# Earlier maxima in spare buffers, a spread LayerNorm and more middle taps on ScalarE in an eight-core attention and feed-forward kernel

### Which function is being tuned?

```python
def attn(inputs, key, value):
    g = gelu(einsum('bld,sd->bls', inputs, key))
    w = g / norm(g, axis=-1) * sqrt(4096)
    return einsum('bls,sv->blv', w, value)

def act_quant(x):                       # per token
    scale = 127.0 / clip(max(abs(x), axis=-1), 1e-05)
    return clip(round(x * scale), -128, 127) / scale

def ffn(x, w1, conv_w, conv_b, w2):     # bit_linear: act_quant(x) times ternary weights
    h = bit_linear(x, w1)               # 1024 -> 4096
    h = depthwise_conv1d(h, conv_w, conv_b)   # 3 taps along the tokens
    h = silu(h)
    return bit_linear(h, w2)            # 4096 -> 1024

x = layernorm(x + attn(x, key, value))
x = layernorm(x + ffn(x, w1, conv_w, conv_b, w2))
```

### Which lines change?

Four edits, all in the feed-forward part and at its start:

- In the first window the maxima go to two buffers of their own (`rm0`, `pm0`, in the place of a token tile that is free by then) and not to `runmax` and `pm`, which lie over other buffers that the last first LayerNorms use. Chunks 0 to 7 are reduced at c = 13 and 14, 8 to 11 at 16, 12 to 19 at 24 and 26, the other twelve after the loop.
- The steps of the last two first LayerNorms are interleaved, and from c = 18 on one per chunk is emitted and not two. In that window `m3` comes ahead of the value matmuls of its chunk. The broadcast of the first window's token scales (`s_prep_b`) is emitted one value pass later; that of the second window's comes after the loop.
- The middle tap goes to ScalarE, and its addition to GpSimd, in every second chunk and not in every third (15 of 32 and not 10, in windows 1 to 7). The last two chunks, and not only the last, have their taps added on VectorE.
- In windows 1 to 7 the second-layer matmuls are dealt out otherwise (19 steps and not 22 in the loop from c = 6 on, then 14 and 36 and not 20 and 32), and so are the last maxima.

The core of the diff:

```diff
+    rm0, pm0 = Z[:, 2048:2560], Z[:, 2560:3072]
...
-        s_prep_b(0, s_prep_a(0, ca[2]), ca[2])
+        return s_prep_a(0, ca[2])
...
     def tap_mid(c):
-        return win[0] > 0 and c % 3 == 1 and c < h32 - 2
+        return win[0] > 0 and c % 2 == 1 and c < h32 - 2
 
     def all_vector(c):
-        return c == h32 - 1
+        return c >= h32 - 2
...
-        eng, sem = ("vector", "ve") if all_vector(c0 + nc_ - 1) else ("gpsimd", "gp")
+        eng, sem = ("vector", "ve") if all_vector(c0) else ("gpsimd", "gp")
...
+    def join_max(w):
+        rm, p2 = (runmax, pm) if w else (rm0, pm0)
+        O("vector", lambda v: v.tensor_tensor(rm[:], p2[:], rm[:], ALU.max),
...
+            if i == nA - 1 and tt == 0:
+                s_prep_b(0, s0_ready, ca[2])
...
+            due.extend(two[0:1] + two[8:9] + two[1:8] + two[9:12] + [yq] + two[12:] + [yq])
...
+    def handover(c):
+
+        if c in (2, 5, 8, 11):
+            border_mm((c - 2) // 3)
+            if c == 2:
+                border_scales()
+        if c in (3, 6, 9, 12):
+            border_corr((c - 3) // 3)
+        if c == 4:
+            emit_yq(*pend_yq.pop(0))
+        if c in (13, 14):
+            part_max(0, 8, TA // 2 * (c - 13), TA // 2 * (c - 12), rm0)
+        if c == 16:
+            part_max(8, 4, 0, TA, pm0)
+            join_max(0)
+        if c in (24, 26):
+            part_max(12, 8, TA // 2 * (c - 24) // 2, TA // 2 * (c - 22) // 2, pm0)
+            if c == 26:
+                join_max(0)
+        if c >= 16:
+            step_due(2 if c < 18 else 1)
...
+            if c < 4:
+                take(mm, 8)
+            elif c >= 6 and c % 4 != 3:
+                take(mm, 1)
+            m3(w1, c)
             if first and c < 16:
                 values(2 * c)
                 values(2 * c + 1)
-            elif c < 4:
-                take(mm, 8)
-            elif c >= 6 and c % 8 != 7:
-                take(mm, 1)
-            m3(w1, c)
...
+            if first:
+                handover(c)
+            else:
+                if c in (12, 20, 28):
+                    part_max(c - 12, 8, 0, TA // 2, runmax if c == 12 else pm)
+                if c in (13, 21):
+                    part_max(c - 13, 8, TA // 2, TA, runmax if c == 13 else pm)
+                    if c > 13:
+                        join_max(w1)
...
-        part_max(24, 4, 0, TA, pm)
-        join_max()
-        take(mm, 20)
-        part_max(28, 2, 0, TA, pm)
-        join_max()
-        part_max(30, 2, 0, TA, pm)
-        join_max()
+        if first:
+
+            while due:
+                step_due()
...
+            s_prep_b(1, s_prep_a(1, diag), diag)
+            part_max(20, 8, 0, TA // 2, pm0)
+            part_max(20, 8, TA // 2, TA, pm0)
+            join_max(0)
+            part_max(28, 4, 0, TA, pm0)
+            join_max(0)
+        else:
+            part_max(16, 8, TA // 2, TA, pm)
+            join_max(w1)
+            part_max(24, 4, 0, TA, pm)
+            join_max(w1)
+            part_max(28, 4, 0, TA, pm)
+            join_max(w1)
```

More of the change, by code:

```diff
@@ L724, in silu @@
             :, c0 // 2:(c0 + nc_) // 2, 0:TA:TA - 1, :]
-        eng, sem = ("vector", "ve") if all_vector(c0 + nc_ - 1) else ("gpsimd", "gp")
+        eng, sem = ("vector", "ve") if all_vector(c0) else ("gpsimd", "gp")
         e_ok = O(eng, lambda g: g.tensor_tensor(
             edge, corr_w[:, w, c0 // 2:(c0 + nc_) // 2, :, :], edge, ALU.add),
-            W(add_tok[c0 + nc_ - 2], add_tok[c0 + nc_ - 1], hl_ok[c0 + nc_ - 1]), sem)
+            W(add_tok[c0 + nc_ - 1], hl_ok[c0 + nc_ - 1]), sem)
         silu_tok[c0 + nc_] = O("scalar", lambda s: s.activation(
@@ L736, in part_max @@
             apply_absolute_value=True),
-            W(silu_tok[c0 + nc_], yqb_free[0], fr["red"], fr["diag"], sc.cur("ve")), "ve")
-    def join_max():
-        O("vector", lambda v: v.tensor_tensor(runmax[:], pm[:], runmax[:], ALU.max),
+            W(silu_tok[c0 + nc_], yqb_free[0], z_free[2], fr["red"], fr["diag"], sc.cur("ve")), "ve")
+    def join_max(w):
+        rm, p2 = (runmax, pm) if w else (rm0, pm0)
+        O("vector", lambda v: v.tensor_tensor(rm[:], p2[:], rm[:], ALU.max),
           W(sc.cur("ve")), "ve")
     def finals_b(w, red_ok):
+        rm, dg = (runmax, diag) if w else (rm0, pm0)
         for c in range(nT):
             O("tensor", lambda t, c=c: t.transpose(
-                pDf[:, 128 * c:128 * (c + 1)], runmax[:, 128 * c:128 * (c + 1)], identf[:]),
-                W(red_ok, last["pD"]) if c == 0 else (), "pe" if c == nT - 1 else None)
+                pDf[:, 128 * c:128 * (c + 1)], rm[:, 128 * c:128 * (c + 1)], identf[:]),
+                W(red_ok, last["pD"], consts_ok) if c == 0 else (), "pe" if c == nT - 1 else None)
         fr["red"] = sc.cur("pe")
@@ L759, in finals_b @@
         s24_ok = sc.cur("ve")
-        d_ok = diag_of(s24[:], s24_ok, diag)
+        d_ok = diag_of(s24[:], s24_ok, dg)
         O("vector", lambda v, w=w: v.tensor_scalar(
@@ L766, in finals_c @@
     def finals_c(w, ready):
-        s2_ok[w] = rows_to_all(pDf[:], last["pD"], ready, diag)
+        s2_ok[w] = rows_to_all(pDf[:], last["pD"], ready, diag if w else pm0)
     NG = 8
@@ L944, in build_core @@
                     if i == nA - 1:
-                        ffn_setup()
+                        s0_ready = ffn_setup()
+            if i == nA - 1 and tt == 0:
+                s_prep_b(0, s0_ready, ca[2])
             if i == nA - 1 and tt == 1:
@@ L973, in values @@
             hc_free[k - 1] = hc_free[k] = fr["hq0"] = fr["hq1"] = sc.cur("pe")
+            two = []
             for tt in (2, 3):
@@ L976, in values @@
                 n = (nA - 1) * nT + tt
-                due.extend(ln1(n, tt, n % 3, pA[:, 512 * b0:512 * b0 + D],
-                               ((pA_free, b0), (pA_free, b0 + 1)), tiles[tt], rl2_ok))
-                due.append(lambda: emit_yq(*pend_yq.pop(0)))
+                two += ln1(n, tt, n % 3, pA[:, 512 * b0:512 * b0 + D],
+                           ((pA_free, b0), (pA_free, b0 + 1)), tiles[tt], rl2_ok)
+            yq = lambda: emit_yq(*pend_yq.pop(0))
+            due.extend(two[0:1] + two[8:9] + two[1:8] + two[9:12] + [yq] + two[12:] + [yq])
         elif k % 2 == 1:
@@ L1021, in build_core @@
                 silu(w1, c - 6, 4)
[L1022 to L1035, removed]
-                        join_max()
[L1037 to L1043, removed]
+            if first:
[7 more added lines that the diff above has]
+                        join_max(w1)
             if c % 2 == 1 and halves:
                 quant(w, 1, halves.pop(0))
-            if c == (25 if first else 7) and w1 + 1 < nW:
+            if c == 9 and not first and w1 + 1 < nW:
                 s_ready = s_prep_a(w1 + 1, diag)
-            if c == (26 if first else 10) and w1 + 1 < nW:
+            if c == 12 and not first and w1 + 1 < nW:
                 s_prep_b(w1 + 1, s_ready, diag)
-            if first and c >= 16:
-                step_due(2)
-            elif 2 <= c < 28:
+            if not first and 2 <= c < 28:
                 step_due()
@@ L1060, in build_core @@
             load_window(w1 + 1)
+        take(mm, 14)
         step_due()
-        part_max(24, 4, 0, TA, pm)
-        join_max()
-        take(mm, 20)
-        part_max(28, 2, 0, TA, pm)
-        join_max()
-        part_max(30, 2, 0, TA, pm)
-        join_max()
+        if first:
+            while due:
+                step_due()
+            scale_rows(T // 128 - nT + 1, T // 128)
+            yw_free[0], yw_free[1] = z_free[0], z_free[1]
+            fr["ct"] = yqb_free[1]
+            for n in range(2):
+                load_y(n)
+            s_prep_b(1, s_prep_a(1, diag), diag)
[11 more added lines that the diff above has]
+            join_max(w1)
         max_ok = sc.cur("ve")
         step_due(2)
-        take(mm, 32)
+        take(mm, 36)
         d_ok = finals_b(w1, max_ok)
```

### What does the profiler show before the change?

One profiled execution on the slowest core, in us unless ns is written; L12 is line 12 of the kernel. 1 busy time (PEld: TensorE's weight loads), 2 busy tenths in 40 slices (PEclk: granted clock), 3 DMA queues, 4 the chain that ended last, 5 costly groups with the idle time before them and its releaser, 6 DMA issues.

```text
span 2105.6 us, 28293 instructions; the slowest of 8 cores (2094.8 to 2105.6 us)
## 1 busy us (share of the span) xinstructions
PE 1874.7 (89%) x8836; PEld 844.1 (40%) x8836; DVE 1365.5 (65%) x2009; ACT 1042.1 (49%) x1404; POOL 582.2 (28%) x601
## 2 busy tenths in 40 slices
PE   6999999988989989999748798897988989889898
PEld 2444444434434444434313343343433434334343
DVE  2246574746567675755686767777777777777773
ACT  4335463613416051333446847568475584765842
POOL 3001101011010100102332716527165271552710
PEclk9999999999999999999968999999999999999999
DMA  9975656454454444573010011011110111101102
GB/s 140 171 177 143 191 153 217 131 142 136 115 169 121 135 151 121 163 205 98 26 45 10 11 41 60 21 41 41 41 61 21 40 40 41 60 21 41 40 21 100
DMA packets 108101, 194.88 MB, mean 93 GB/s; under 512 B 20912, under 2 KB 49584, under 8 KB 106928
## 3 DMA queue, kind: packets, MB, share of 16 engines
q1 hardware_dynamic: 90416, 125.95, 19.9%
q0 software_dynamic: 17536, 67.12, 13.4%
HBM read 167.87 MB, written 50.33 MB: 104 GB/s over the span
## 4 chain that ended last, share of the span: by engine, by line
PE 49%; DVE 19%; issue 11%; ACT 6%; POOL 6%; another core or an unknown queue 5%; DMA 3%; DVEq 1%; POOLq 0%; ACTq 0%; SPq 0%
PE pA L485 16%; PE pB L871 15%; PE pA L799 12%; POOL R L711 4%; PE pB L652 4%; DVE X L700 4%; DVE Z L734 4%; DVE X L662 2%; ACT X L678 2%; DVE Z L778 2%; ACT R L729 1%; DMA w2T_sc<-X 1%; POOL R L726 1%; DMA w1T_sc<-X 1%
## 5 line engine op out<-in xcount | busy, mean ns | idle before, releaser
L652 PE MATMUL pB<-xT_sb,R 128*128 128x512 bf16 x2048 | 493.8, 389 | 97.8 <-DVE X L662 97.8
L799 PE MATMUL pA<-R 128*128 128x512 fp8e4 x2048 | 484.9, 385 | 25.4 <-DVE Z L819 20.7
L871 PE MATMUL pB<-xT_sb,R 128*128 128x512 bf16 x2048 | 459.2, 386 | 46.3 <-ACT R L879 27.7
L485 PE MATMUL pA<-R 128*128 128x512 bf16 x1984 | 444.2, 381 | 3.6 <-DVE Z L400 2.6
L711 POOL TENSOR_TENSOR R<-X,R 128x512 f32<-128x512 f32 x248 | 324.1, 1314 | 380.1 <-DVE X L700 261.3
L652 PEld LDWEIGHTS pB<-xT_sb,R 128*128 128x128 fp8e4 x2048 | 199.0, 99 | 364.8 <-issue 147.7
L879 ACT ACTIVATE R<-pB 128x512 bf16<-128x512 f32 x256 | 152.3, 595 | 337.4 <-PE pB L871 337.1
L871 PEld LDWEIGHTS pB<-xT_sb,R 128*128 128x128 bf16 x2048 | 200.8, 99 | 294.5 <-issue 67.1
L799 PEld LDWEIGHTS pA<-R 128*128 128x128 bf16 x2048 | 202.1, 99 | 283.1 <-issue 56.3
L678 ACT ACTIVATE X<-X,cwb_sb 128x512 f32<-128x512 f32 x256 | 205.9, 804 | 180.1 <-DVE X L662 175.3
L485 PEld LDWEIGHTS pA<-R 128*128 128x128 bf16 x1984 | 194.1, 99 | 235.9 <-issue 11.2
(11 more groups left out here) (97 smaller groups left out, 1154.7 us busy)
## 6 DMA issues: line engine op xcount, KB each, us to landing
X<-w1T SPq DMA_DIRECT2D x128, 256.0 KB, 3.7
X<-w2T SPq DMA_DIRECT2D x128, 256.0 KB, 3.4
Z<-x POOLq DMA_DIRECT2D x32, 512.0 KB, 4.5
y_sc<-Z POOLq DMA_DIRECT2D x32, 512.0 KB, 4.2
Z<-y_sc SPq DMA_DIRECT2D x32, 512.0 KB, 3.2
out<-Z SPq DMA_DIRECT2D x32, 512.0 KB, 2.6
xT_sb<-xT POOLq DMA_DIRECT2D x8, 1024.0 KB, 11.3
R<-kT POOLq DMA_DIRECT2D x16, 512.0 KB, 37.5
```

Of the source, the lines that this page charges most:

```text
L485: O("tensor", lambda t: t.matmul(dst, g_sb[:, k * TA + 128 * tt:k * TA + 128 * (tt + 1)], V_sb[:, k * D + dw * h:k * D + dw * (h + 1)], st ...
L652: O("tensor", lambda t, c=c, j=j, lo=lo: t.matmul(pB[:, lo:lo + TA], W1T[:, j * H + 128 * c:j * H + 128 * (c + 1)], yqTw[:, j * TA:(j + 1) ...
L799: O("tensor", lambda t, k=k, h=h, tt=tt, pr=pr: t.matmul(pA[:, 1024 * pr + 512 * h:1024 * pr + 512 * (h + 1)], hq[:, TA * k + 128 * tt:TA ...
L871: O("tensor", lambda t, ss=ss, j=j, lo=lo: t.matmul(pB[:, lo:lo + TA], KT[:, kcol(ss, j):kcol(ss, j) + 128], xT_sb[:, j * TA:(j + 1) * TA] ...
```

### How long did it take before?

| what | value |
|---|---|
| median of 3 runs | 2147.0 us (2125.57 to 2296.57) |
| the profiled execution, its own time | 2107.1 us |
| its span on the slowest core | 2105.6 us (cores 2094.8 to 2105.6) |
| mean granted TensorE clock | 0.966 |
| TensorE (PE) matmul busy | 1874.7 us (89%) |
| VectorE (DVE) busy | 1365.5 us (65%) |
| ScalarE (ACT) busy | 1042.1 us (49%) |
| GpSimd (POOL) busy | 582.2 us (28%) |
| chain that ended last | PE 49%, DVE 19%, issue 11%, ACT 6%, POOL 6% |

### What did the forecast say?

VectorE's ordered queue bounds the first window from chunk 16; later no engine is full, the chain hops between them. Gains of 10, 3 and 10 make about 23 us off the profiled 2107; with the median before at 2147, 2103 us, range 2062 to 2148.

### Faster or slower?

Run time went down by 3.0%.

The changed kernel has a median of 2056.68 us (2046.01 to 2233.8, four runs), the kernel before 2136.28 us (2110.49 to 2296.57, four runs). The ratio is 0.9697 with a 95% interval of 0.9628 to 0.9765: 3% faster. The medians take in every execution; the ratio leaves disturbed ones out. The profiled executions fell from 2107.1 to 2046.89 us.

The account below looks back on a forecast made before the run.

Parts of the forecast that it names:

- The first window, 10 us from the maxima and the smoother LayerNorms: First feed-forward window, chunks 16 to 31: VectorE's queue shrinks some 7 us, its waits some 5, the end grows 2; net 10 less.
- The broadcast of the token scales, 3 us: Ahead of the first window: the token-scale broadcast, where TensorE idled 2.26 us before a slow 1.72, gives back about 3 us.
- The seven windows, 1 to 2 us each: Seven later windows: gain capped by TensorE's 11.2 us of waits for VectorE per window; 1 to 2 us each, 10 in all.
- The middle taps as relief of VectorE's queue: Later windows' loop: five more taps leave VectorE (5.0 us, part of 7.9 us of waits) for GpSimd (7.0 us) and ScalarE.
- The danger that was named: Seven later windows: single middle-tap buffer stalls ScalarE, 5 us lost each, median about 2165 us; slower by over 2%: 0.09.

### Why the prediction named the right side and not the size

The main cause of the measured gain lies in the seven later feed-forward windows, where 52.8 of core 7's 57.2 us came off (930.9 to 878.2 us; 48.3 us in the mean of the eight cores). Three edits there remove waits of TensorE that stand behind one another: more middle taps on ScalarE, the evacuation of a finished PSUM pair ahead of the last maxima, and the reduction of chunks 16 to 23 moved from chunks 27 and 28 to chunk 28 and behind the loop. These three alone, in the kernel before, took 47.6 us off the windows. Two alone did not do it: taps and evacuation took 29.1 and 33.3 us singly and only 23.8 together.

**The direction and the total.** The prediction was 2103 us, with a range of 2062 to 2148; the median was 2056.68, just below the range. It held a change within 2% to be likelier (0.58) than a gain of over 2% (0.33); the gain was 3%. The side of the point forecast was right and its size too small: it counted 23 us off the profiled execution, and 60 came off (2107.1 to 2046.89). It then raised the sum by 19 us, because the median of before stood above the profiled execution; the new median stood 10 us above its own.

**The first window, 10 us from the maxima and the smoother LayerNorms.** This step held. It said that VectorE's queue sets the pace from chunk 16 on, and that its work there shrinks by 7 us and its waits by 5, with 2 us more behind the loop. On core 7 the stretch from the matmuls of chunk 16 to the first quantization fell from 83.6 to 73.8 us: VectorE's work by 5.0 (68.75 to 63.77) and its waits by 4.8. The 91.00 us that the step read were a stretch that began two chunks earlier, which did not enter the sum. The gain goes with this window's own edits: on core 7 the whole first window took 166.7 to 167.3 us in the four kernels that have them and 175.2 to 177.2 in the five that have not. What each of them gave was not run apart.

**The broadcast of the token scales, 3 us.** This step failed. The wait of 2.26 us at the broadcast went, but it came back a little later: the third chunk waited 4.96 and not 1.50 us, since VectorE's first product still stands behind the LayerNorm steps of the last full tile. Its eight matmuls then took 3.57 and the eight behind them 2.98 us, 1.89 each before. From the row norms to chunk 16 core 7 took 93.3 us and not 92.8, so nothing of the 3 us was left, and the whole first window gained 9.4 us, not 13.

**The seven windows, 1 to 2 us each.** Here the size was lost. The step said that TensorE waits only 11.2 us a window for VectorE's products, that the gain is capped there, and that only VectorE's shorter queue would draw on it: 10 us in all. The term measured 7.5 us a window (52.8 / 7). Over the seven windows the waits for products fell from 84.9 to 53.7 us, 4.5 a window and more than twice the term, and the waits for the evacuation, which the cap left out, from 23.2 us to nothing. Two things were missing in the step. The first was that wait of the second-layer matmuls for the evacuation, which stood on the page of before with 20.7 us: 1.85 us at the end of one kind of window, 3.81 at the other, where the next 20 matmuls then took 7.11 and not 4.48 us. One moved line that takes no work from any engine removed it and gave 33.3 us. The second was the place of a reduction: with more taps on ScalarE and the evacuation moved, VectorE stood 4.50 us at chunk 27 for a silu, chunk 28's product stood behind it, and TensorE waited 4.31 us for that product. A chunk later the reduction waited 0.92 us, and the windows shrank by another 23.8 us (907.2 to 883.3).

**The middle taps as relief of VectorE's queue.** Half right. Five taps did leave VectorE in each window (22 to 17), and taken back from the changed kernel they cost 12.0 us in seven windows, 1.7 each, which is the predicted size. In the kernel before they were worth 29.1 us: TensorE's waits for products fell by 13.0 us (84.9 to 71.9), which again is the predicted size, but its waits for the evacuation fell by 14.2 (23.2 to 9.0). The one behind the loop was gone, since VectorE came to the evacuation 1.5 us sooner and TensorE came later, held up by slow matmuls at the last chunk. It is the same wait that moving the evacuation removes, so the two do not add. Together they even gave less than the taps alone: TensorE was idle as long (86.1 and 85.9 us), and its matmuls took 821.3 and not 815.8 us.

**The danger that was named.** The prediction's strongest way to the other side was that the single middle-tap buffer would make ScalarE stand for GpSimd's additions. The wait is there. In five windows (1230 to 1880 us) ScalarE's middle taps waited this long for GpSimd's additions in the changed kernel, and VectorE's products for those taps, by the view of waits (us in total, times, longest us):

```profile
ACT Z L691 <- POOL R L716: 19.0, 30, 1.7
DVE X L663 <- ACT Z L691: 46.0, 28, 3.3
```

In the kernel before, the view shows no wait like the first; the second was

```profile
DVE X L662 <- ACT Z L690: 1.4, 6, 0.3
```

It did not decide the sign: TensorE itself waited only 8.1 us in a window for VectorE's products in the changed kernel, against 11.3 and 12.7 in the two kinds of window before. With the evacuation already moved and the reduction still at chunk 27, adding the taps did cost: the windows grew by 9.6 us (897.6 to 907.2). The price put on the danger, 2165 us, was not on the base of the forecast: 35 us lost less 13 gained give 2169 from the old median of 2147, and 35 lost in place of 10 gained give 2148 from the 2103.

**What stays open.** The other edits of the windows (fewer second-layer steps in the loop, the last two chunks on VectorE, a merged last reduction) make the last 5.2 us (883.3 to 878.2), of which 2.2 are matmuls that only moved behind the last broadcast; they were not run apart. Nor was the moved reduction run without both of the other two edits. In the changed kernel TensorE still stands some 4.2 us once in six of the seven windows, in the middle of the loop, for a product behind the reduction of chunks 0 to 7; no run moved that one.

### What carries over to other kernels?

When the profile shows matmuls waiting for a PSUM evacuation, look at what stands ahead of that evacuation in its engine's order: moving one line, with the same work on every engine, gave 33.3 of 930.9 us here, a little more than shifting five of 22 middle taps off VectorE did (29.1). Gains of edits that shorten the same chain do not add, and the wait that follows must be found before the next edit pays: two that gave 29.1 and 33.3 us gave 23.8 together, and 47.6 once a reduction was emitted one chunk later. Place a reduction in an in-order queue where its input is already there, since all that stands behind it waits too, and put movable vector work beside a long run of matmuls that needs nothing from it.

### What did the runs show of the hardware that was not expected?

Waits of TensorE of nearly one length were followed by matmuls at either of its two clock levels. In the kernel before, on core 7, eight matmuls of 512 columns took 1.89 us behind a wait of 3.54 us in one window, at a granted clock of 1.00 (2.4 GHz), and 3.17 us behind a wait of 3.52 us in another, at a mean of 0.57. With the evacuation moved they took 3.42 us behind a wait of 3.54 us and 3.46 us behind one of only 2.48, both at a mean of 0.53; with both edits they took 3.57 us behind 4.31 us, at 0.50 (1.2 GHz). So the length of the wait alone did not decide.

Which matmuls were slow changed the wait that came next. Where the last chunk's eight matmuls took 3.17 us, TensorE came later to the evacuation, stood 1.85 us, and the next 20 matmuls took 4.48 us at 1.00; where they took 1.89 us, it stood 3.81 us and the 20 took 7.11 us at a mean of 0.62. The window with the early slow stretch took 131.7 us, the one with the late one 134.6.
